# GRU stage: order of the first group's loads, operand splits and constants

## The diff under test

For the first group only, SyncE now issues right behind its x: the message biases, `yf`, conv2's constants with `form`, `yr`, the adjacency, `xg`, and behind all of these `w_hh`, the gate biases and `w_ih`. The semaphores are regrouped to fit. ScalarE and VectorE split x of group 0 without waiting for conv2's constants; those constants, the splits of the inverse transform and of `yf` now come inside the first group's message step (the VectorE part behind the copy of `right_t`, the ScalarE part ahead of `left_t` and, for `xs`, behind the message split), and both weight splits come behind the first group's similarity. TensorE's wait for the transform's low part moves from ahead of the messages to ahead of the first inverse transform. From the second group on nothing differs.

```diff
--- before.py
+++ after.py
@@ -1022,8 +1022,8 @@
         ps_y = ctx.enter_context(nc.psum_tensor("c_ps_y", [P, B, D], F32))
 
         s_w = sem("message_weights_loaded")
-        s_wg = [sem("w_hh_loaded"), sem("w_ih_loaded")]
-        s_b = sem("biases_loaded")
+        s_wg = [sem("w_hh_and_biases_loaded"), sem("w_ih_loaded")]
+        s_b = sem("message_biases_loaded")
         s_wh = sem("weights_high")
         s_wl = sem("weights_low")
         s_c = sem("constants")
@@ -1100,15 +1100,35 @@
         def _(sp):
             sp.dma_start(wm_raw[:, :, :], w_ms).then_inc(s_w, 16)
 
-            def rest():
-
-                for dst, src in ((di_raw[:, :], dft_i), (dr_raw[:, :], dft_r), (bn[:, :, :], bn2), (mk[:, :], masks)):
+            def adjacency(g, v):
+                sp.dma_start(at[:, v], adj_t[:, bass.ts(g, T)].rearrange("p (b m) -> p b m", b=B)).then_inc(s_at[v], 16)
+
+            def y_of(g, v):
+                sp.dma_start(yf[:, v], y_spec[:, bass.ts(g, B)]).then_inc(s_yf[v], 16)
+
+            def y_rest_of(g, v):
+                for row, part in enumerate((0, 1, 0)):
+                    rows = slice(row * (RR // 3), (row + 1) * (RR // 3))
+                    sp.dma_start(yr[rows, v].bitcast(F32), y_rest[part, bass.ts(g, B)].rearrange("g d c -> (g d) c")).then_inc(s_yr[v], 16)
+
+            def x_again(g, u):
+                sp.dma_start(xg[:, u], x1_t[:, :, bass.ts(g, T)]).then_inc(s_xg[u], 16)
+
+            def first_group():
+
+                for dst, src in ((bs_row[:, 0, :], b_se.partition_broadcast(P)), (bs_row[:, 1, :], b_se.partition_broadcast(P)),
+                                 (bm_row[:, 0, :], b_msg.partition_broadcast(P)), (bm_row[:, 1, :], b_msg.partition_broadcast(P))):
+                    sp.dma_start(dst, src).then_inc(s_b, 16)
+                y_of(0, 0)
+                for dst, src in ((di_raw[:, :], dft_i), (dr_raw[:, :], dft_r), (bn[:, :, :], bn2), (mk[:, :], masks), (fm[:, :], form)):
                     sp.dma_start(dst, src).then_inc(s_k2, 16)
-                for dst, src in ((bs_row[:, 0, :], b_se.partition_broadcast(P)), (bs_row[:, 1, :], b_se.partition_broadcast(P)), (fm[:, :], form),
-                                 (bm_row[:, 0, :], b_msg.partition_broadcast(P)), (bm_row[:, 1, :], b_msg.partition_broadcast(P)), (bi[:, :, :], b_ih), (bh[:, :, :], b_hh)):
-                    sp.dma_start(dst, src).then_inc(s_b, 16)
-                for n, (dst, src) in enumerate(((wh_raw[:, :, :], w_hh), (wi_raw[:, :, :], w_ih))):
-                    sp.dma_start(dst, src).then_inc(s_wg[n], 16)
+                y_rest_of(0, 0)
+                adjacency(0, 0)
+                x_again(0, 0)
+                sp.dma_start(wh_raw[:, :, :], w_hh).then_inc(s_wg[0], 16)
+                sp.dma_start(bi[:, :, :], b_ih).then_inc(s_wg[0], 16)
+                sp.dma_start(bh[:, :, :], b_hh).then_inc(s_wg[0], 16)
+                sp.dma_start(wi_raw[:, :, :], w_ih).then_inc(s_wg[1], 16)
 
             def step(i, u, k, live):
                 if live(0):
@@ -1116,21 +1136,19 @@
                     reached(sp, s_xl, g - 1)
                     sp.dma_start(x1[:, u], x1_t[:, :, bass.ts(g, T)]).then_inc(s_x[u], 16)
                     if isinstance(i, int) and i == 0:
-                        rest()
-                if live(1):
+                        first_group()
+                if live(1) and not (isinstance(i, int) and i == 1):
                     g, v = i - 1, 1 - u
                     reached(sp, s_aa, g - 1)
-                    sp.dma_start(at[:, v], adj_t[:, bass.ts(g, T)].rearrange("p (b m) -> p b m", b=B)).then_inc(s_at[v], 16)
+                    adjacency(g, v)
                     reached(sp, s_yl, g - 1)
-                    sp.dma_start(yf[:, v], y_spec[:, bass.ts(g, B)]).then_inc(s_yf[v], 16)
+                    y_of(g, v)
                     reached(sp, s_inv, KD * (g - 1))
-                    for row, part in enumerate((0, 1, 0)):
-                        rows = slice(row * (RR // 3), (row + 1) * (RR // 3))
-                        sp.dma_start(yr[rows, v].bitcast(F32), y_rest[part, bass.ts(g, B)].rearrange("g d c -> (g d) c")).then_inc(s_yr[v], 16)
-                if live(2):
+                    y_rest_of(g, v)
+                if live(2) and not (isinstance(i, int) and i == 2):
                     g = i - 2
                     reached(sp, s_xa, 2 * g - 2)
-                    sp.dma_start(xg[:, u], x1_t[:, :, bass.ts(g, T)]).then_inc(s_xg[u], 16)
+                    x_again(g, u)
                 if live(4):
                     g = i - 4
                     reached(sp, s_yo, B * g + B)
@@ -1168,17 +1186,23 @@
                 reached(act, s_gz, 2 * g - 2)
                 nc.scalar.activation(ch[:, v, j], t2[:, j], ACT.Relu).then_inc(s_ch, 1)
 
+            def x_shifted(g, v):
+
+                loaded(act, s_xg, 1, g, v)
+                reached(act, s_t2, 2 * KD * g)
+                for j in range(KD):
+                    nc.scalar.activation(xs[:, j], xg[:, v, j], ACT.Identity, bias=shift2[:, j:j + 1]).then_inc(s_xs, 1)
+
+            def y_high(g, w):
+                loaded(act, s_yf, 1, g, w)
+                reached(act, s_inv, KD * g)
+                nc.scalar.activation(yh[:, :, :], yf[:, w], ACT.Copy).then_inc(s_yh, 1)
+
             def step(i, u, k, live):
                 ga, v = i - 2, u
                 gg = i - 3
-                if isinstance(i, int) and i == 1:
-                    act.wait_ge(s_k2, 64)
-                    nc.scalar.activation(di[:, 0], di_raw[:, :], ACT.Copy).then_inc(s_dh, 1)
-                    nc.scalar.activation(dr_h[:, :], dr_raw[:, :], ACT.Copy).then_inc(s_dh, 1)
-                    act.wait_ge(s_n2c, 4)
-                if isinstance(i, int) and i == 2:
-                    act.wait_ge(s_wg[0], 16)
-                    nc.scalar.activation(wh_h[:, :, :], wh_raw[:, :, :], ACT.Copy).then_inc(s_wh, 1)
+                first = isinstance(i, int) and i == 2
+                if isinstance(i, int) and i == 3:
                     act.wait_ge(s_c, 1)
                 if live(3):
                     r_tanh(gg, 0)
@@ -1191,12 +1215,13 @@
                                              scale=rstd[:, b:b + 1]).then_inc(s_yo, 1)
                 if live(3):
                     n_tanh(gg, 0)
-                if live(2):
-
-                    loaded(act, s_xg, 1, ga, v)
-                    reached(act, s_t2, 2 * KD * ga)
-                    for j in range(KD):
-                        nc.scalar.activation(xs[:, j], xg[:, v, j], ACT.Identity, bias=shift2[:, j:j + 1]).then_inc(s_xs, 1)
+                if live(2) and not first:
+                    x_shifted(ga, v)
+                if first:
+                    act.wait_ge(s_k2, 80)
+                    nc.scalar.activation(di[:, 0], di_raw[:, :], ACT.Copy).then_inc(s_dh, 1)
+                    nc.scalar.activation(dr_h[:, :], dr_raw[:, :], ACT.Copy).then_inc(s_dh, 1)
+                    y_high(0, 0)
                 if live(2):
                     reached(act, s_lt, ga + 1)
                     reached(act, s_d, ga)
@@ -1206,6 +1231,9 @@
                     nc.scalar.activation(mh[:, :, :], mpre[:, :, :], ACT.Relu).then_inc(s_mh, 1)
                 if live(3):
                     z_tanh(gg, 0)
+                if first:
+                    act.wait_ge(s_n2c, 4)
+                    x_shifted(ga, v)
                 if live(2):
                     reached(act, s_d, ga + 1)
                     reached(act, s_aa, ga)
@@ -1214,7 +1242,9 @@
                     reached(act, s_nm, KD * ga)
                     nc.scalar.activation(ah, aa[:, :, :], ACT.Copy).then_inc(s_ah, 1)
                     xconv_high(ga, v, 0)
-                if isinstance(i, int) and i == 2:
+                if first:
+                    act.wait_ge(s_wg[0], 48)
+                    nc.scalar.activation(wh_h[:, :, :], wh_raw[:, :, :], ACT.Copy).then_inc(s_wh, 1)
                     act.wait_ge(s_wg[1], 16)
                     nc.scalar.activation(wi_h[:, :, :], wi_raw[:, :, :], ACT.Copy).then_inc(s_wh, 1)
                 if live(3):
@@ -1238,9 +1268,8 @@
                     loaded(act, s_x, 1, g, w)
                     reached(act, s_gz, 2 * g - 2)
                     nc.scalar.activation(xh[:, w], x1[:, w], ACT.Copy).then_inc(s_xh, 1)
-                    loaded(act, s_yf, 1, g, w)
-                    reached(act, s_inv, KD * g)
-                    nc.scalar.activation(yh[:, :, :], yf[:, w], ACT.Copy).then_inc(s_yh, 1)
+                    if not (isinstance(i, int) and i == 1):
+                        y_high(g, w)
 
             pipeline(act, groups, 5, step)
 
@@ -1275,14 +1304,14 @@
 
             def constants():
 
-                dve.wait_ge(s_b, 112)
+                dve.wait_ge(s_wg[0], 48)
                 nc.vector.tensor_tensor(bsum[:, :, :], bi[:, 0:2, :], bh[:, 0:2, :], ALU.add).then_inc(s_c1, 1)
                 dve.wait_ge(s_c1, 1)
```

(35 more changed lines are left out.)

## What the kernel has to compute

```python
h = relu(bn1(conv1(x)));  h = bn2(conv2(h))            # conv2 has 17 taps
x_conv = relu(h + x)
s = x @ w_se.T + b_se                                  # 3 numbers per node
sq = sum(s * s, -1)
A = exp(-(sq[:, :, None] + sq[:, None, :] - 2.0 * einsum('bnd,bmd->bnm', s, s))) * mask
msg = relu(x @ w_msg.T + b_msg)
x_in = concatenate([x_conv, einsum('bnm,bmd->bnd', A, msg)], -1)
gi, gh = x_in @ w_ih.T + b_ih, x @ w_hh.T + b_hh
r, z = sigmoid(gi_r + gh_r), sigmoid(gi_z + gh_z)
out = (1 - z) * tanh(gi_n + r * gh_n) + z * x
```

## Baseline

| | |
|---|---|
| median of 3 runs | 2004.91 us (2003.54 to 2005.52) |
| profiled execution: time, span | 2005.56 us, 2003.7 us |
| busy share of the span: PE, PEld, DVE, ACT | 94%, 83%, 73%, 55% |
| stretch 880 to 891 us: PE busy, granted clock | 0.00 us, 0.50 |
| 891 to 901 us | 2.94 us, 0.50 |
| 901 to 911 us | 4.13 us, 0.50 |
| 911 to 921 us | 6.08 us, 0.50 |
| 926 to 931 us | 5.00 us, 0.57 |
| 931 to 936 us | 5.00 us, 1.00 |
| 970 to 1980 us | 1010.00 us, 1.00 |

### Profiler output for the unedited kernel

The page is one execution under the profiler, slowest core; times in us unless marked ns, Lnnn a source line. Parts: engine busy times, 40 slices in busy tenths (PEclk is TensorE's granted clock), DMA queues, the critical chain, the costliest instruction groups (busy, mean ns, idle before and its releaser), DMA issues.

```text
span 2003.7 us, 35040 instructions
## 1 busy us (share of the span) xinstructions
PE 1891.9 (94%) x11046; PEld 1656.4 (83%) x11046; DVE 1465.8 (73%) x2976; ACT 1111.6 (55%) x2062; POOL 417.0 (21%) x374
## 2 busy tenths in 40 slices
PE   5999999996999899957999999999999999999997
PEld 4888888885899889956888888888888888888886
DVE  3888888887566688846777777777777777777774
ACT  4888888885566677734444444444444444444442
POOL 2666666664444200000000000000000000000000
PEclk9999999998999999977999999999999999999999
DMA  5688888775333598861121212121212121212200
GB/s 175 219 270 274 289 293 287 271 272 198 107 98 99 181 287 279 279 213 64 64 85 60 88 57 90 55 92 53 94 51 96 51 97 50 97 49 98 77 32 22
DMA packets 184169, 281.13 MB, mean 140 GB/s; under 512 B 14286, under 2 KB 126644, under 8 KB 179860
## 3 DMA queue, kind: packets, MB, share of 16 engines
q1 hardware_dynamic: 184084, 280.10, 41.8%
HBM read 178.60 MB, written 101.45 MB: 140 GB/s over the span
## 4 chain that ended last, share of the span: by engine, by line
PE 53%; issue 1%; DVE 1%; DMA 1%; SPq 0%; ACT 0%; POOLq 0%; POOL 0%; ACTq 0%; DVEq 0%
PE c_ps_g L1498 39%; PE c_ps_m L1476 5%; PE c_ps_m L1507 2%; PE c_ps_y L1533 1%; PE c_ps_m L1509 1%; PE c_ps_y L1591 1%; PE c_ps_m L1591 1%; PE c_ps_m L1508 1%; DMA c_yf<-y_spec 1%; PE c_ps_s L1576 0%; PE c_ps_y L1592 0%; PE c_ps_m L1592 0%; PE c_ps_s L1547 0%; PE c_ps_g L1550 0%; DVE c_wi_l L1441 0%
## 5 line engine op out<-in xcount | busy, mean ns | idle before, releaser
L1267 POOL TENSOR_TENSOR c_rstd<-c_var_eps,c_neg_half 128x4 f32<-128x4 f32 x32 | 32.3, 1008 | 1077.9 <-DVE c_var_eps L1405 1077.9
L1190 ACT ACTIVATE c_yo<-c_ps_y,c_shift,c_rstd 128x256 f32<-128x256 f32 x128 | 61.9, 564 | 168.6 <-DVE c_shift L1413 168.6
L1498 PE MATMUL c_ps_g<-c_ch,c_wi_l 128*128 128x512 f32 x384 | 154.4, 402 | 0.0
L1498 PE MATMUL c_ps_g<-c_nh,c_wi_l 128*128 128x512 f32 x384 | 153.7, 400 | 0.0
L1498 PE MATMUL c_ps_g<-c_xh,c_wh_l 128*128 128x512 f32 x384 | 152.2, 396 | 0.0
L1498 PE MATMUL c_ps_g<-c_xl,c_wh_h 128*128 128x512 f32 x384 | 152.1, 396 | 0.0
L1498 PE MATMUL c_ps_g<-c_xh,c_wh_h 128*128 128x512 f32 x384 | 151.9, 396 | 0.0
L1498 PE MATMUL c_ps_g<-c_ch,c_wi_h 128*128 128x512 f32 x384 | 151.6, 395 | 0.0
L1498 PE MATMUL c_ps_g<-c_cl,c_wi_h 128*128 128x512 f32 x384 | 151.5, 395 | 0.0
L1498 PE MATMUL c_ps_g<-c_nl,c_wi_h 128*128 128x512 f32 x384 | 151.4, 394 | 0.0
L1498 PE MATMUL c_ps_g<-c_nh,c_wi_h 128*128 128x512 f32 x384 | 151.0, 393 | 0.0
(11 more groups left out here) (218 smaller groups left out, 6158.0 us busy)
## 6 DMA issues: line engine op xcount, KB each, us to landing
w_spec<-a_spec SPq DMA_DIRECT2D x32, 1088.0 KB, 8.2
m_w<-w_spec SPq DMA_DIRECT2D x34, 1024.0 KB, 7.0
a_xt<-in_x_t SPq DMA_DIRECT2D x64, 256.0 KB, 3.4
a_xn<-in_x_n SPq DMA_DIRECT2D x64, 256.0 KB, 5.0
x_t<-a_x1t SPq DMA_DIRECT2D x64, 256.0 KB, 4.5
s_x<-x_t SPq DMA_DIRECT2D x64, 256.0 KB, 3.0
y_spec<-x_spec SPq DMA_DIRECT2D x64, 256.0 KB, 5.4
c_x<-x_t SPq DMA_DIRECT2D x32, 512.0 KB, 4.1
```

The source lines that it names most:

```text
L1190: nc.scalar.activation(yo[:, b], ps_y[:, b], ACT.Identity, bias=shift[:, b:b + 1], scale=rstd[:, b:b + 1]).then_inc(s_yo, 1)
L1267: nc.gpsimd.tensor_tensor(rstd[:, :], var_eps[:, :], neg_half[:, :], ALU.pow).then_inc(s_rstd, 1)
L1498: last = nc.tensor.matmul(out, stationary, moving, start=(count == 0), stop=(count == total - 1))
```

## Expected

TensorE is busy without a gap from about 970 us, so start-up savings ahead of the gates should stay saved: 10.2 + 3 - 4.3 - 1.5 = 7.4 us less, forecast 1997.5 us, range 1994.0 to 2001.0.

## Measured

The edit hardly moved the run time (-0.42%).

| | before | after |
|---|---|---|
| median | 2003.73 us (2003.52 to 2005.52, 6 runs) | 1995.69 us (1994.63 to 1996.14, 6 runs) |
| ratio | | 0.9958, 95% interval 0.9948 to 0.9968 |
| profiled execution: time, span | 2005.56 us, 2003.7 us | 1994.94 us, 1993.0 us |

By the medians the kernel is 8.0 us faster; by the ratio, 0.42%.

A forecast was written before the change was run, and what follows sets the result against it.

The forecast's parts named there:

- the wait of TensorE between the two halves of the messages: GRU start-up: 11.23 us idle while the bias addition stood behind the split of yf; removed but for about 1 us, 10.2 less.
- the split of x: GRU start-up: waits for x alone, landing at about 885.5 us, instead of conv2's constants at 888.92; some 3 us less.
- 4.3 us ahead of the first inverse transform: Added path: copy of right_t 0.7 us, conv2's constants with the transform's low parts 2.4, low part of yf 1.2.
- The distances: First group, start-up: claimed to come about 9 us earlier, after the savings and the added 4.3 us.
- the split of w_hh ahead of that of w_ih: ScalarE, behind the distances: w_hh must be split before w_ih, 1.5 us more.
- The sum of the terms: Where the gates begin: 10.2 + 3 - 4.3 - 1.5 = 7.4 us less.
- the clock's rise: TensorE, some microseconds into the gates: the rise from the lower clock moves along with them, give or take 2 us.
- late weights: Gates' weights, issued last, land 10 us after the splits want them: whole gain eaten, about 2006 us; thought unlikely.

## Afterwards

### Why the prediction was right

The main cause of the 8.0 us (2003.73 to 1995.69 us, ratio 0.9958, 0.9948 to 0.9968) is that the first group's path through the start-up of the GRU stage no longer waits, in any engine's program order, for a transfer that it does not need or that stands late in the queue. The largest part was an idle stretch of TensorE between the two halves of the first group's message matmuls: 11.2 us before, 0.9 us after. TensorE's program is full behind that start-up to nearly the end, so the start-up's gain is the kernel's gain: the second inverse transform of the first group, behind which TensorE does not stop until the last groups, began 8.0 us earlier after the stage's first transfer (34.97 instead of 43.01 us). The runs show that it takes both halves of the change: with the new order of the transfers alone the kernel took 2000.61 us (ratio 0.998) and that point came 4.0 us earlier; with the new order on the engines alone it took 1998.91 us (ratio 0.998) and the point came 4.4 us earlier. The medians of these two lie 3.6 and 5.3 us below the 2004.19 us of the kernel before in the same comparison. And they show that it is not yf alone: with the split of w_hh put back ahead of the messages, and all else as after the change, the kernel took 2004.02 us (ratio 1.0001, 0.9992 to 1.001), the whole gain lost, with TensorE idle for 10.3 us at the place where it had been idle for 11.2. That run cost just the whole gain by a coincidence of sizes: 9.4 us later at the messages and 1.4 us saved later make 8.0. Against the kernel before, its messages were still 4.3 us early, and that went into conv2's constants and the low part of yf, which the change puts ahead of the first inverse transform.

The prediction said 1997.5 us with a range of 1994.0 to 2001.0. Of the 1.8 us between that and the measured 1995.69, 1.2 lie in the time it started from, 2004.91 us of three runs against 2003.73 of six, and 0.6 in its sum. It reasoned by terms:

- It took the wait of TensorE between the two halves of the messages, 11.2 us, for a wait of VectorE's program order: the bias addition stood behind the split of yf. It counted 10.2 us less. Measured: the wait fell from 11.2 to 0.9 us, 10.3 us less. Moving that one split in the kernel before, with no transfer touched, made it 2000.03 us (ratio 0.9983), so the reading of program order was right, and so was that the transfers must follow for the rest. The traces agree: with the split of w_hh put back, the 10.3 us of TensorE ended with the bias addition, which needs neither w_hh nor the gate biases and only stood behind them in VectorE's program.
- It let the split of x begin when x lands, 3 us earlier. Measured: 3.3 us (5.06 instead of 8.36 us after the stage's first transfer).
- It added 4.3 us ahead of the first inverse transform for the copy of right_t (the similarity's right operand), conv2's constants and the low part of yf. Measured: a new wait of TensorE there of 4.3 us. The distances were then to come about 9 us earlier; they came 9.4 us earlier.
- It added 1.5 us for the split of w_hh ahead of that of w_ih. Measured: 1.4 us, the growth of TensorE's wait for the message sums.
- The sum of the terms was 7.4 us less where the gates begin, and 8.0 were measured. The sizes account for 0.5 of these 0.6 us: the wait gave 0.1 us more than its term, the split of x 0.3 more, and the split of w_hh cost 0.1 less.
- It took the clock's rise to move along with the gates, give or take 2 us. In the profiles it came 6.6 us behind the second inverse transform before and 4.0 us after, 2.6 us nearer and so a little outside that allowance; the stretch took 1.1 us less. In the profiles of the four partial changes the distance was 3.2 to 4.0 us too, and 6.6 us stands only in the single profile of the kernel before. Whether that is scatter or belongs to the old start-up is not shown. Together with the next point it leaves 0.2 us, and the medians differ by the 8.0 us of the start-up.
- What it did not see: the last eight transposes, behind an idle 2.83 us, took 1.09 us in the profile of before and 1.97 us in the five others, 0.9 us given back. The granted clock there was 1.00 in the profile of before and 0.50 in the others. The idle time is the same in all; whether the lower clock there is the rule also for the kernel before can't be told from its one profile.
- It named late weights as the strongest danger. They landed in time: ScalarE began the split of w_hh with no wait for it, 26.8 us after the stage's first transfer. Its price for late weights was loose: 10 us added to 1997.5 make 2007.5, and not about 2006. The danger was real in the other direction: where w_hh is wanted early, it cost the full 8 us.

Three of my expectations of the runs had a size wrong, by reading the landing of the large transfer and not what the engine truly waits for. The transfers' order alone was to gain 4.8 us and its trace showed 4.0: the split of w_hh waited for the gate biases until 17.1 us after the stage's first transfer, and not for w_hh until 15. The engines' order alone was to gain 6.0 us and its trace showed 4.4: x for the residual landed at 25.85 us as computed, but the shift that reads it stands ahead of the similarity's exponential in ScalarE's program, so the exponential began 3.6 us later than after the whole change. Putting the split of w_hh back was to cost 6 us and cost 8: the wait ended with the gate biases, 3 KB issued behind the 768 KB of w_hh.

### What to carry to other kernels

In a start-up, list for each engine in program order which transfer each instruction waits for, and sort both the queue and the engines' programs by when the first unit of work needs the result; one piece of work that waits for a late transfer, put ahead of the critical path, cost 8 us by itself (2004.02 against 1995.69 us). Sorting the transfers alone or the engines alone gave about half each, because the other order then binds. Where a large load and the small constants issued behind it share a semaphore, the wait ends with the last of the small ones (16.8 us after the stage's first transfer, where the load itself landed at 15.2), and a later piece of work on the same engine pays for it even when it needs neither. Idle time ahead of the critical path is the place for such work, and the changed kernel still has some: conv2's constants had landed when ScalarE took them at 890.24 us, while VectorE sat idle for 3.06 us until 892.53; and w_hh had landed before ScalarE sat idle for 3.67 us until 901.59. Using these two gaps against the waits of 4.3 us and 1.4 us that the change adds was not tried.

### What the runs showed of the hardware

Small transfers landed about when the large one issued ahead of them did. In the new queue the two gate biases of 3 KB, issued right behind the 768 KB of w_hh, took 5.4 and 5.9 us; counted from the stage's first transfer, w_hh landed at 14.8 us and they at 15.3 and 16.3. In the old queue conv2's 4 KB constants, issued 1.7 us behind the 512 KB of x, took 3.5 us and landed at 5.6 us, and x landed at 5.8. From the view of transfers of the kernel before:

```profile
c_bn<-in_bn SPq DMA_DIRECT2D x1, 4.0 KB, 3.5
```

Transfers of the first group after the change, size and time to landing:

```profile
c_work<-in_w_hh SPq DMA_DIRECT2D x1, 768.0 KB, 5.6
...
c_bi<-in_b_ih SPq DMA_DIRECT2D x1, 3.0 KB, 5.4
c_bh<-in_b_hh SPq DMA_DIRECT2D x1, 3.0 KB, 5.9
```

The Trainium skill (DMA: Bandwidth & Descriptors, Queues, rings and completion order) states that on each DMA engine descriptors are consumed in ring order, but that a later one may finish its write before an earlier one. By the ring order the 3 KB are taken up behind the 768 KB on the engines that carry both, and the trace agrees for the landings: the biases came 0.4 and 1.4 us behind w_hh.

Two things differed between the profiles. The time up to the GRU stage was 877.26 to 881.03 us over six profiles, with the same code ahead of it. TensorE's rise from 1.2 to 2.4 GHz (granted clock 0.50 to 1.00) came 3.2 to 6.6 us behind the same point of the program; there the start-ups differ in code, and one profile of each can't part scatter from an effect. Behind the idle 2.83 us near the end the granted clock was 0.50 in five profiles and 1.00 in one. A profile of one execution is therefore good for the order of events and the waits, and a difference of 8 us in 2000 is to be read stage by stage, each from its own first instruction.
